# Both FFN weights written as ternary plus a shift of 12, with FFN1's constant taken out by a row sum on VectorE

**Profile.** The page is one execution under the profiler, slowest core; times in us unless marked ns, Lnnn a source line. Parts: engine busy times, 40 slices in busy tenths (PEclk is TensorE's granted clock), DMA queues, the critical chain, the costliest instruction groups (busy, mean ns, idle before and its releaser), DMA issues.

```text
span 1772.7 us, 33190 instructions; the slowest of 8 cores (1762.1 to 1772.7 us)
## 1 busy us (share of the span) xinstructions
PE 1572.1 (89%) x10745; PEld 878.8 (50%) x10806; DVE 1386.2 (78%) x2204; ACT 1171.2 (66%) x1954; POOL 156.0 (9%) x201
## 2 busy tenths in 40 slices
PE   2788879788788878858999999999999999999996
PEld 1555556555555545524454445454544444444443
DVE  3677788678888888776888787878787878787865
ACT  3678788677778778727666656575757575757571
POOL 0111111111111111100000000000000000000000
PEclk9899999889998899879999999999999999999998
DMA  8878889785888777896010101010101010101000
GB/s 276 265 212 261 269 290 284 240 301 181 262 261 252 247 227 234 264 209 191 33 40 28 45 25 48 25 49 24 48 25 48 25 48 25 48 25 48 25 25 24
DMA packets 76345, 241.89 MB, mean 136 GB/s; under 512 B 8720, under 2 KB 26256, under 8 KB 71696
## 3 DMA queue, kind: packets, MB, share of 16 engines
q1 hardware_dynamic: 75456, 236.09, 42.2%
q0 software_dynamic: 720, 3.67, 1.4%
HBM read 200.93 MB, written 42.47 MB: 137 GB/s over the span
## 4 chain that ended last, share of the span: by engine, by line
PE 59%; DVE 15%; DMA 10%; issue 7%; ACT 6%; POOL 1%; SPq 1%; DVEq 1%; ACTq 0%; POOLq 0%
PE F L812 24%; PE F1a L797 13%; PE F1b L797 12%; DMA s_E<-lts 4%; PE KO L607 4%; DMA s_w1r<-qw1s 2%; PE TPa L720 2%; PE TPb L720 2%; DVE s_wst L1008 1%; DVE s_xres L874 1%; DVE s_ksm L901 1%; DVE s_Ab L952 1%; DMA pts<-s_ltp 1%; ACT s_E L1337 1%; ACT s_wst L1288 1%
## 5 line engine op out<-in xcount | busy, mean ns | idle before, releaser
L812 PE MATMUL F<-s_w2r,s_qhfm 128*128 128x512 fp8e4 x2048 | 465.4, 381 | 1.0 <-ACT s_qhfm L1362 1.0
L812 PEld LDWEIGHTS F<-s_w2r,s_qhfm 128*128 128x128 bf16 x2048 | 195.7, 98 | 215.2 <-issue 5.0
L797 PE MATMUL F1a<-s_w1r,s_qxfm 128*128 128x512 fp8e4 x1024 | 233.1, 381 | 5.9 <-ACT s_qxfm L1362 5.5
L797 PE MATMUL F1b<-s_w1r,s_qxfm 128*128 128x512 fp8e4 x1024 | 231.6, 379 | 0.0
L1474 ACT ACTIVATE s_gel<-F1a,s_c1col 128x1024 f16<-128x1024 f32 x64 | 71.0, 1109 | 182.4 <-PE F1a L797 182.4
L607 PE MATMUL KO<-s_wk,s_xnT 128*128 128x512 bf16 x452 | 135.1, 465 | 42.3 <-DVE s_xres L874 37.5
L797 PEld LDWEIGHTS F1a<-s_w1r,s_qxfm 128*128 128x128 bf16 x1024 | 100.4, 98 | 127.9 <-issue 8.4
L1337 ACT ACTIVATE s_E<-s_E,s_ebias 128x128 f32<-128x128 f32 x512 | 156.1, 389 | 10.7 <-POOL s_E L530 10.7
L797 PEld LDWEIGHTS F1b<-s_w1r,s_qxfm 128*128 128x128 bf16 x1024 | 98.9, 98 | 113.5 <-issue 0.2
L1016 DVE TENSOR_REDUCE s_sm<-s_gel 128x1 f32<-128x4096 f16 x32 | 141.4, 4420 | 3.5
L1481 ACT ACTIVATE s_junk<-s_gel 128x1024 f16<-128x1024 f16 x128 | 134.2, 1048 | 6.1 <-ACT s_gel L1474 0.4
(11 more groups left out here) (177 smaller groups left out, 2715.3 us busy)
## 6 DMA issues: line engine op xcount, KB each, us to landing
s_E<-lts SPq DMA_DIRECT2D x32, 1024.0 KB, 9.0
s_wst<-w1T SPq DMA_DIRECT2D x64, 512.0 KB, 9.4
s_wst<-w2T SPq DMA_DIRECT2D x64, 512.0 KB, 9.1
s_xin<-x SPq DMA_DIRECT2D x32, 512.0 KB, 9.2
s_Pb<-pts SPq DMA_DIRECT2D x64, 256.0 KB, 9.9
s_xres<-x SPq DMA_DIRECT2D x32, 512.0 KB, 10.2
x2s<-s_xres SPq DMA_DIRECT2D x32, 512.0 KB, 8.5
s_xq<-x2s SPq DMA_DIRECT2D x32, 512.0 KB, 4.3
```

The source lines that it names most:

```text
L797: i = e.matmul(out, qxfm[c % 2][:, kc * 128:(kc + 1) * 128], w1r[:, lo:lo + 512], start=False, stop=(kc == 7), skip_group_check=seeded)
L812: i = e.matmul(F2[:, eh * 512:(eh + 1) * 512], qhfm[:, kc * 128:(kc + 1) * 128], w2r[:, kc * D + eh * 512:kc * D + (eh + 1) * 512], start= ...
```

**Old kernel.**

| | before |
|---|---|
| median of 3 (lowest, highest) | 1770.69 us (1770.18, 1771.33) |
| profiled execution: time, span of its slowest core | 1774.38 us, 1772.7 us |
| busy over the span: PE, VectorE, ScalarE, GpSimd | 89%, 78%, 66%, 9% |
| chain that ended last, by engine | PE 59%, DVE 15%, DMA 10%, issue 7%, ACT 6% |
| mean granted TensorE clock of the cores | 0.956 to 0.960 of full speed |
| highest GB/s of the page's 40 slices | 301, 290, 284 |

**Computes.**

```python
def layernorm(x, w, b):
    mu = jnp.mean(x, axis=-1, keepdims=True)
    v = jnp.mean(jnp.square(x - mu), axis=-1, keepdims=True)
    return (x - mu) * jax.lax.rsqrt(v + 1e-5) * w + b
def act_quant_fake(x):
    scale = 127.0 / jnp.clip(jnp.max(jnp.abs(x), axis=-1, keepdims=True), 1e-5, None)
    return jnp.clip(jnp.round(x * scale), -128.0, 127.0) / scale
def weight_quant_fake(w):
    scale = 1.0 / jnp.clip(jnp.mean(jnp.abs(w)), 1e-5, None)
    return jnp.clip(jnp.round(w * scale), -1.0, 1.0) / scale
def bitlinear(x, w, b):          # values only
    return jnp.einsum('btd,hd->bth', act_quant_fake(x), weight_quant_fake(w)) + b
def ffn(x):
    h = bitlinear(layernorm(x, ln1_w, ln1_b), w1, b1)      # 1024 -> 4096
    h = layernorm(gelu(h), ln2_w, ln2_b)
    return bitlinear(h, w2, b2)                            # 4096 -> 1024
# attn: gated linear attention, 16 heads of 64, state S = r*S + (1-r)*v k^T per step
x = x + _layernorm(attn(_layernorm(x)))
x = x + _layernorm(ffn(_layernorm(x)))
```

**Change tried.** The clip of a weight tile becomes max on ScalarE (Relu, without the rounding constant) and min plus a constant on VectorE, one operation each, for every tile. The constant is -1 + 12 or -1 - 12, alternating with the block of 128 input rows; the value is rounded when it is written as fp8 (steps of 1 between 8 and 16), so the stored weights are t + 12 or t - 12 with t in -1, 0, 1. The product so has a surplus of 12 times (sum of the quantised row over even blocks minus that over odd ones). In FFN2 it is the same for all columns of a row and falls out in the last layernorm. In FFN1 VectorE forms it for each chunk with three new operations behind the write of the quantised row, and ScalarE's seed takes it as its bias. As every block now needs that seed, the matmuls with `dsc` go; two plain matmuls open each of the two PSUM tiles once, ahead of seeds 0 and 1.

```diff
@@ -167,7 +167,7 @@
     h1 = [sb2("h1a", [128, D], F16), sb2("h1b", [128, D], F16)]
     qxfm = [sb2("qxfm0", [128, D], BF16), sb2("qxfm1", [128, D], BF16)]
     identh = sb2("identh", [128, 128], F16)
-    dsc = sb2("dsc", [128, 128], BF16)
+    osum = sb2("osum", [128, 64], F32)
     rc1 = sb2("rc1", [128, 2], F32)
     bns = sb2("bns", [128, 12], F32)
     mv1 = sb2("mv1", [128, 2], F32)
@@ -297,7 +299,13 @@
 
 
     sum_at = {c: list(range(5 * (c - 1), min(64, 5 * c))) for c in range(1, 14)}
-    clipped_by_scalar = lambda n: n % 4 == 2
+    SHIFT = 12.0
+
+
+    def shift_of(n):
+
+        k = n // 4 if n < 32 else n
+        return SHIFT if k % 2 == 0 else -SHIFT
 
     Q0, Q1 = 14, 29
     round_mid, round_end, clip_mid, clip_end = {}, {}, {}, {}
@@ -710,6 +718,17 @@
                                  wo_sb[:, kc * D + eh * 512:kc * D + (eh + 1) * 512],
                                  start=(kc == 0), stop=(kc == 7))
             i.then_inc(o_full, 1)
+
+        def open_pair(n):
+
+            if n == 0:
+                e.wait_ge(b1_in, 16)
+            else:
+                e.wait_ge(yfm_out, NTT)
+            for half in range(2):
+                i = e.matmul(F1[n][:, half * 512:(half + 1) * 512], identb[:], b1x[:, 0:512],
+                             start=True, stop=True)
+            i.then_inc(opened, 1)
 
         fills = 0
 
@@ -766,12 +785,15 @@
                 e.wait_ge(qx_ready, 1)
                 transposes(h1[0], 0)
                 fills += 1
+                open_pair(0)
             y_out_(c)
             if p + 1 < NP:
                 for k in range(2, 4):
                     qv_proj(p + 1, 4 * i + k)
                     qn += 1
             o_proj(c)
+            if c == NTT - 1:
+                open_pair(1)
             if c == 13:
                 e.wait_ge(wsum_ready, 1)
                 e.wait_ge(sf_done, c + 1)
@@ -779,24 +801,16 @@
 
         def ffn1(c, j):
             n = 4 * c + j
-            seeded = n >= 2
-            if seeded:
-                e.wait_ge(seed_done, n - 1)
+            e.wait_ge(seed_done, n + 1)
             if c == 0:
                 e.wait_ge(w1_in[j], 16)
-                e.wait_ge(b1_in, 16)
-                e.wait_ge(yfm_out, NTT)
             for half in range(2):
                 out = F1[n % 2][:, half * 512:(half + 1) * 512]
-                if not seeded:
-
-                    lo = j * 1024 + half * 512
-                    e.matmul(out, dsc[:], b1x[:, lo:lo + 512], start=True, stop=False)
                 for kc in range(8):
                     lo = kc * HID + j * 1024 + half * 512
                     i = e.matmul(out, qxfm[c % 2][:, kc * 128:(kc + 1) * 128],
                                  w1r[:, lo:lo + 512], start=False, stop=(kc == 7),
-                                 skip_group_check=seeded)
+                                 skip_group_check=True)
             i.then_inc(f1_full, 1)
 
         def ffn2(d, b):
@@ -998,18 +1012,10 @@
             k = 64 + n
             e.wait_ge(wr_ready, n + 1)
             L.settle()
-            if clipped_by_scalar(n):
-
-                if n >= 4:
-                    e.wait_ge(wqo_st[n % 4], 16 * (n // 4))
-                L.done(e.tensor_scalar(wqo[n % 4][:], wst[k % 6][:], 2.0, -1.0, ALU.min, ALU.add,
-                                       saturate=False), fw_q)
-                return
-            step(e.tensor_scalar(wst[k % 6][:], wst[k % 6][:], -BIGM, 1.0, ALU.add, ALU.min))
             if n >= 4:
                 e.wait_ge(wqo_st[n % 4], 16 * (n // 4))
-            L.settle()
-            L.done(e.tensor_scalar(wqo[n % 4][:], wst[k % 6][:], -1.0, None, ALU.max, saturate=False), fw_q)
+            L.done(e.tensor_scalar(wqo[n % 4][:], wst[k % 6][:], 2.0, shift_of(n) - 1.0, ALU.min,
+                                   ALU.add, saturate=False), fw_q)
 
         def scale_of(src, s0, out, iw):
 
@@ -1047,10 +1053,17 @@
             c1 = c1col[:, c % 2:c % 2 + 1]
             scale_of(h, sm1[:, 4:6], c1, 0)
             step(e.reciprocal(rc1[:, c % 2:c % 2 + 1], c1))
-            if c == 0:
-                L.settle()
-                step(e.tensor_scalar(dsc[:], identb[:], rc1[:, 0:1], None, ALU.mult))
             L.done(e.tensor_scalar(h[:], h[:], sm1[:, 5:6], MAGIC, ALU.mult, ALU.add), qx_ready)
+
+            off = osum[:, 16 + c % 2:17 + c % 2]
+            L.settle()
+            step(e.tensor_reduce(osum[:, 0:8], h[:].rearrange("p (k x) -> p k x", k=8), AX.X, ALU.add))
+            L.settle()
+            step(e.tensor_reduce(osum[:, 8:10], osum[:, 0:8].rearrange("p (k two) -> p two k", two=2),
+                                 AX.X, ALU.add))
+            L.settle()
+            L.done(e.tensor_scalar(off, osum[:, 9:10], osum[:, 8:9], SHIFT, ALU.subtract, ALU.mult),
+                   off_ready)
 
         def norm_hidden(c):
             g = gel[c % 2]
@@ -1291,12 +1304,7 @@
             k = 64 + n
             e.wait_ge(fw_in[k % 6], 16 * (k // 6 + 1))
             w = wst[k % 6][:]
-            if clipped_by_scalar(n):
-                step(e.activation(w, w, AF.Identity, bias=bigm[:], scale=swcol[:, n // 32:n // 32 + 1]))
-                L.settle()
-                L.done(e.activation(w, w, AF.Relu, bias=smo[:, 2:3]), wr_ready)
-                return
-            L.done(e.activation(w, w, AF.Identity, bias=bigm[:],
+            L.done(e.activation(w, w, AF.Relu, bias=ones[:, 0:1],
                                 scale=swcol[:, n // 32:n // 32 + 1]), wr_ready)
 
         def gate_norm(p):
@@ -1458,9 +1466,13 @@
 
         def seed(n):
             c, j = n // 4, n % 4
-            e.wait_ge(qx_ready, c + 1)
-            e.wait_ge(gel_done, n - 1)
+            e.wait_ge(off_ready, c + 1)
+            if n < 2:
+                e.wait_ge(opened, n + 1)
+            else:
+                e.wait_ge(gel_done, n - 1)
             L.done(e.activation(F1[n % 2][:], b1x[:, j * 1024:(j + 1) * 1024], AF.Identity,
+                                bias=osum[:, 16 + c % 2:17 + c % 2],
                                 scale=rc1[:, c % 2:c % 2 + 1]), seed_done)
 
         def gelu(c, j):
@@ -1485,6 +1497,8 @@
                 e.wait_ge(f2_blk, 4 * (d - 1) + b + 1)
             unload_t(qhfm[:, b * 1024:(b + 1) * 1024], qh_fill[4 * d + b])
 
+        seed(0)
+        seed(1)
         for c in range(NTT + 1):
             d = c - 1
             for j in range(4):
```

More of the change, by code:

```diff
@@ L280, in build_program @@
     seed_done = sem("seed_done")
+    off_ready = sem("off_ready")
+    opened = sem("opened")
     gsq_done = sem("gsq_done")
```

**Estimate beforehand.** VectorE was taken to pace the quantising stage and, its round lengthened past PE's, the FFN stage. 1770.7 - 24 (quantising) - 1 (bias matmuls gone) + 36 (FFN lag) = 1782 us, range 1766 to 1798.

**Effect.** The edit cost 1.3% of the run time.

| | before | after |
|---|---|---|
| median of five runs | 1771.33 us | 1794.87 us |
| ratio to the kernel before, 95% interval | | 1.0126 (1.0108 to 1.0144) |
| profiled execution: time, span of its slowest core | 1774.38, 1772.7 us | 1790.92, 1789.2 us |
| first FFN1 matmul of core 0 / 4 / 7 | 787.6 / 791.7 / 783.3 us | 751.1 / 753.4 / 761.5 us |
| first start to last start of FFN1's matmuls on `F1a`, all eight cores | 928.6 to 929.3 us | 976.3 to 976.7 us |

The account below looks back on a forecast made before the run.

Parts of the forecast that it names:

- the hidden second limit: FFN stage: behind PE, busy at 29.86 us per chunk, VectorE's round of 29.54 us is almost all work, gaps and GpSimd answers.
- the price of the operation: FFN stage, VectorE: row sum like the 1.22 us reduction plus two tiny operations, about 1.8 us; round becomes 31.3 us.
- the quantising stage's gain: Quantising stage: VectorE operations worth 38 us go, but only 3 us of each of 8 pairs return, about 24 us.
- the reserve that was subtracted: FFN stage, hidden row to its transposes: 7.6 to 8.8 us free before PE notices; about 36 us reach the end.
- the lag itself: FFN stage: VectorE falls behind from chunk 1 to chunk 30 by 1.8 + 29 x 1.48 = 45 us.
- strongest way to the other side: Quantising, held by VectorE alone, returns 38 us plus some ScalarE, about 42; longer round costs 34; about 1762 us; faster: 0.13.

**Why the prediction was right in direction and gave only half of the loss.**

The prediction was 1782 us, 11 us slower; measured were 1794.87 us, 22 to 24 us slower. That lies in its range, but the loss is twice the one forecast.

**The main cause.** In the FFN stage VectorE works through a fixed round per chunk, and that round was already 29.54 us long beside PE's 29.86. The row sum (a reduction of 1.22 us and two small operations, with the gaps between them) adds 1.82 us and makes it 31.36. From then on VectorE sets the pace, and the stage grows by 47.4 us. With the row sum taken out and all else of the change kept, the stage was back at its earlier length (929 us from the first to the last FFN1 matmul, against 976.5 with it), and the kernel took 1747.8 us beside 1773.3 us of the kernel before. With the sum computed but used by nobody the kernel took 1794.1 us. The 47.4 us less the 25 us or so that the slowest core gained in the quantising stage are the 22 us measured.

**Right: the hidden second limit.** A busy share did not show it: VectorE was busy 326.59 of 400 us before. Laid out in time, the remaining 5.2 us of its round were gaps of 0.1 us between dependent operations and three answers from GpSimd, 0.80 us each, and not free time. The Trainium skill, page "Perfetto Trace Analysis", section "Identifying the Most-Contended Engine", takes the occupancy of VectorE as a fair measure of how close to roofline it is. In this trace that is 82%; by the round it was 29.54 of 29.86, or 99%. Here the measurement decides.

**Right: the price of the operation.** It was put at 1.8 us a round from a reduction of the same size, and 1.82 was measured. The Trainium skill, page "VectorE: DVE Perf Modes", section "The perf-mode tier table", says that `tensor_reduce` knows only the slowest rate, whatever the type. The trace agrees: 1.22 us for 1024 fp16 columns, while the `tensor_scalar` on the same row just before took 0.47 us.

**Right: the quantising stage's gain.** 24 us were predicted, 3 a pair of chunks, and not the 38 us of the operations that went. A pair became 3.3 us shorter (46.56 to 43.26 us), from the first to the last chunk of the quantising the eight cores gained 24.4 us as their mean, and the kernel without the row sum, with all else of the change, gained 26 us. Why the rest did not come is not shown. After the change PE, VectorE and ScalarE are each busy 76 to 83% of that stage, the DMA engines 86%, and VectorE's clip waits 13.4 us in all for the stores that free the buffers it writes (3.0 us before); which of these took the rest, no run separates.

**Wrong: the reserve that was subtracted.** The prediction subtracted a reserve of 7.6 to 8.8 us, by which VectorE may fall behind before PE has to wait, and read it off the path from the hidden row to its transposes (ready at about 1713.0 us, used at 1720.64). That was not the tightest path. ScalarE's seed for the next chunk already ran at the edge: in the kernel before it waited for the quantised input row in some rounds, 0.3 us at most (from 1000 to 1299 us). The unload of hidden block 2 stands behind it in ScalarE's queue, and PE wants that block at once. So PE was already stopped for 0.95 us in the second round in which VectorE was late:

```profile
837.89 3.61 PE L826 MATMUL F<-s_w2r,s_qhfm 128*128 128x512 fp8e4 x16 [0.95 <-ACT s_qhfm L1370]
```

The lag up to this point is what the reserve really was. These are VectorE's turns for the hidden row of chunk 30, first before, then after:

```profile
1698.78 0.16 DVE L1059 TENSOR_REDUCE s_sm<-s_gsum 128x1 f32<-128x4 f32 x1
```

```profile
1717.84 0.15 DVE L1072 TENSOR_REDUCE s_sm<-s_gsum 128x1 f32<-128x4 f32 x1
```

At chunk 30 VectorE stood later than before by 49.3 us, counted from the first FFN1 matmul: 1717.84 - 761.5 = 956.3 us against 1698.78 - 791.7 = 907.1 us. PE's stretch grew by 47.4 us. The reserve was about 2 us, and 7 of the 11 us by which the stage's growth was forecast too low are here. With the unloads of hidden blocks 2 and 3 put ahead of the seeds in ScalarE's program, PE could run 5.9 us further ahead and the stretch fell from 976.5 to 970.6 us. That shows that the queue order had eaten most of the reserve.

**Wrong: the lag itself, by 4 us.** The prediction took 29 rounds of 31.34 us. From chunk 1 (803.90 us) to chunk 30 (1717.84 us) they took 913.94 us, 31.52 each; a single clean round is 31.36. The difference is an operation that starts about 0.3 us later than it does in the other rounds, once in each of 14 of the 29 rounds. The kernel before had eleven such late starts in its 29 rounds, and its 0.3 us of free time a round took them up. A round that sets the pace has no such cushion. What starts them late, the traces don't show, and no run was made for it.

**The prediction's strongest way to the other side** was a quantising stage that gives back all 38 us and more. It did not come: that part of the change gave 26 us.

**What to carry to other kernels.**

Before work is added to an engine that is not the bottleneck, lay one of its rounds out in time and add up work, gaps and answers from other engines; compare that with the bottleneck's round, not the busy shares. If the new round is longer, the loss is the difference times the number of rounds, and only a small reserve may be taken off: follow every in-order queue between the two engines and take the shortest slack, of the first operation that someone stands behind. A gain in another stage need not offset it by all the work that went there: here 38 us of VectorE's operations gave 24 to 26 us.

**What the runs showed of the hardware.**

- ScalarE's seed took 1.21 us with a column as bias and 1.12 us without, for 128x1024 written to PSUM, as medians over the seeds of either PSUM tile (1208 and 1207 ns after, 1118 and 1117 ns before).
- The write as fp8 cost VectorE nothing over a write as f32: 704 ns against 711 ns as means for 128x1024 elements from f32, and 694 ns for either as the median, in the kernel before.
- PE's granted clock stayed at 1.00, its upper level of 2.4 GHz, from 900 to 1300 us although PE stood idle 19 us of these 400, in pieces of at most 1.7 us.
- Weights of 11 to 13 in size in place of -1, 0 and 1 changed nothing in PE's time: 929 us for the FFN1 stretch with either, where the row sum was left out.
